# Quads 0 and 1 of the first batch stacked by selection products on TensorE, and another order for the first stage

**Trace summary.** The page is one execution under the profiler, slowest core; times in us unless marked ns, Lnnn a source line. Parts: engine busy times, 40 slices in busy tenths (PEclk is TensorE's granted clock), DMA queues, the critical chain, the costliest instruction groups (busy, mean ns, idle before and its releaser), DMA issues.

```text
span 326.6 us, 6053 instructions; the slowest of 8 cores (322.7 to 326.6 us)
## 1 busy us (share of the span) xinstructions
PE 271.6 (83%) x2365; PEld 135.9 (42%) x2365; DVE 202.5 (62%) x336; ACT 141.1 (43%) x203; POOL 68.9 (21%) x96
## 2 busy tenths in 40 slices
PE   0497522997999799997979969989899989999895
PEld 0135110242333253332323322323688935888642
DVE  4589895377788578796857956738166470344400
ACT  0020011444778665885777757877612102111100
POOL 2040711021352132444310350014123000000000
PEclk9999555599999999999979998999999999999999
DMA  5568997214467776379965754332121100000000
GB/s 141 176 176 245 304 269 283 81 32 165 142 179 225 230 223 206 111 197 265 291 194 190 197 191 144 122 92 69 46 71 49 49 2 32 35 0 2 0 32 34
DMA packets 32408, 44.84 MB, mean 137 GB/s; under 512 B 5790, under 2 KB 23142, under 8 KB 32380
## 3 DMA queue, kind: packets, MB, share of 16 engines
q1 hardware_dynamic: 24292, 27.23, 26.8%
q0 software_dynamic: 4864, 14.13, 15.6%
q10 hardware_dynamic: 3224, 3.10, 3.0%
HBM read 17.35 MB, written 2.51 MB: 61 GB/s over the span
## 4 chain that ended last, share of the span: by engine, by line
PE 58%; DMA 11%; DVE 10%; SPq 7%; ACT 6%; issue 5%; ACTq 2%; POOL 0%; DVEq 0%; POOLq 0%
PE ps_j L1024 12%; PE ps_u L1139 9%; PE ps_g L1139 9%; PE ps_d L1151 9%; DMA spread<-words 7%; PE ps_o L1067 6%; PE ps_s L1032 4%; SPq L360 4%; PE ps_t L1032 4%; PE ps_s L1012 4%; ACT probs L647 3%; DVE onehot L795 3%; DMA lut_b<-lut 3%; ACTq L360 2%; DVE mx L785 2%
## 5 line engine op out<-in xcount | busy, mean ns | idle before, releaser
L785 DVE TENSOR_REDUCE mx<-ps_s 128x2 f32<-128x1024 f32 x64 | 77.4, 1220 | 40.7 <-PE ps_s L1032 40.7
L1024 PE MATMUL ps_j<-onehot,diag 128*32 128x512 fp8e4 (+1 forms) x1056 | 71.8, 393 | 10.3 <-DVE onehot L795 6.7
L647 ACT ACTIVATE probs<-ps_t 128x1024 f32<-128x1024 f32 x64 | 65.4, 1023 | 32.8 <-PE ps_t L1032 32.0
L795 DVE TENSOR_SCALAR onehot<-spread,bits 128x1024 uint32<-128x1024 uint32 (+1 forms) x66 | 49.8, 764 | 6.7 <-PE ps_j L1024 6.7
L652 ACT ACTIVATE w<-ps_j 128x512 f16<-128x512 f32 (+1 forms) x66 | 39.0, 591 | 14.5 <-PE ps_j L1024 13.7
L1032 PE MATMUL ps_s<-ks,qs 64*128 64x512 f32 x128 | 35.4, 552 | 11.6 <-DVE mx L785 9.2
L1024 PEld LDWEIGHTS ps_j<-onehot,diag 128*32 128x32 f16 x1056 | 23.2, 97 | 47.7 <-issue 17.4
L501 POOL DMA_DIRECT2D idx_sb<-idx x33 | 21.5, 652 | 98.4 <-ACT words L376 94.3
L1032 PE MATMUL ps_t<-qs,ks 64*128 64x512 f32 x128 | 30.1, 467 | 12.2 <-DMA qs<-mt 8.0
L1067 PE MATMUL ps_o<-probs,vt 128*17 128x512 f32 x256 | 35.0, 622 | 0.3
L376 ACT ACTIVATE words<-idx_sb 128x512 uint16<-128x512 int32 (+1 forms) x33 | 20.4, 619 | 33.7 <-DMA spread<-words 20.3
(11 more groups left out here) (112 smaller groups left out, 188.2 us busy)
## 6 DMA issues: line engine op xcount, KB each, us to landing
spread<-words SPq DMA_DIRECT2D x112, 128.0 KB, 2.9
idx_sb<-idx POOLq DMA_DIRECT2D x32, 256.0 KB, 3.7
ks<-kp SPq DMA_DIRECT2D x18, 128.0 KB, 3.4
qs<-qp SPq DMA_DIRECT2D x18, 128.0 KB, 2.9
spread<-words ACTq DMA_DIRECT2D x16, 128.0 KB, 6.0
xn<-x SPq DMA_DIRECT2D x2, 512.0 KB, 6.8
cm<-ctx SPq DMA_DIRECT2D x2, 512.0 KB, 9.6
qs<-mask_rows POOLq DMA_DIRECT2D x8, 128.0 KB, 4.2
```

Of the source, the lines that this page charges most:

```text
L647: act.activation(probs[:, g % 2, 2 * pp:2 * pp + 2, :], ps_t[:], ACT.Exp, scale=0.25).then_inc(exp_done, 1)
L785: dve.tensor_reduce(mx[:, s % 2, col:16:8], place_of(("step", b, n)), X, ALU.max).then_inc(ring_out, 1)
L795: ins = dve.tensor_scalar(onehot[:, k % 2, t, :, 0:n], half, (3, 1)[t], bits16[:].bitcast(U32), (ALU.logical_shift_left, ALU.logical_shift ...
L1024: ins = pe.matmul(ps_j[Q * g:Q * g + Q, 0:wide], diag[:, part, e, :], ones[:, e // 2:2 * wide:2], start=e == 0, stop=e == LQ - 1)
```

**Starting point.**

| what | value |
|---|---|
| median of three timed runs | 329.45 us (327.94 to 329.69) |
| the profiled execution's own time | 328.37 us |
| span of its slowest core, shown here | 326.6 us |
| spans of the eight cores | 322.7 to 326.6 us |
| busy: TensorE, VectorE, ScalarE, GpSimd | 83%, 62%, 43%, 21% of the span |
| DMA packets of the core | 44.84 MB, mean 137 GB/s |
| transfers ks<-kp (a slot of a stack) | 128.0 KB each, median 3.4 us from issue to landing |
| exponential of a turn, 128x1024 on ScalarE | mean 1023 ns |

**Computes.**

```python
def _L0_xattn_ref(target, source, target_mask, source_mask, Wq, bq, Wk, bk, Wv, bv):
    q = jnp.einsum('oc,bct->bot', Wq, target) + bq[None, :, None]
    k = jnp.einsum('oc,bcs->bos', Wk, source) + bk[None, :, None]
    v = jnp.einsum('oc,bcs->bos', Wv, source) + bv[None, :, None]
    q, k, v = (a.reshape(b, 16, 16, -1) for a in (q, k, v))        # 16 heads of 16 rows
    dot = jnp.einsum('bhdt,bhds->bhts', q, k) / math.sqrt(16)
    mask = target_mask[:, :, :, None] * source_mask[:, :, None, :]
    dot = mask * dot - (1.0 - mask) * 1000000.0
    amap = jax.nn.softmax(dot, axis=-1) * mask
    return jnp.einsum('bhts,bhds->bhdt', amap, v).reshape(b, 256, t)

def _L0_ffn_ref(x, lut, gate_idx, up_idx, down_idx):               # weights are lut[idx], 16 values
    h = jax.nn.silu(x @ lut[gate_idx].T) * (x @ lut[up_idx].T)
    return h @ lut[down_idx].T

x = x + _L0_xattn_ref(_layernorm(x), ctx, mask, mask, ...)         # x, ctx (16, 256, 512) float32
x = x + _L0_ffn_ref(_layernorm(x), lut, gate_idx, up_idx, down_idx)
```

**Modification.** Quads 0 and 1 of batch item 0 are stacked by TensorE: products with 0/1 selection matrices (`sel`, `msel`, built on GpSimd) place the parts of q and k, and those of the mask, in PSUM, from where ScalarE copies them to `qs` and `ks`. Quads 2 and 3, and batch item 1, still use DMA. Besides, the weights of q and k are loaded in halves, in another order; 32 products with zeros are put ahead of the first projection; the mask parts are made on all partitions; ScalarE takes over the raising of the parts; the first eight steps come before the turns, the other eight in the first five turns; one group of one-hot tiles instead of two is made before the turns; loads of x and ctx of batch item 1 come behind the words and maxima; and the spreading of the first words goes from ScalarE's queue to SyncE's.

The diff, cut to its core (left out are new tiles and semaphores, helpers that name the place and the parts of an entry, and the same operations under new names):

```diff
 QPART = (0, 0, 1)
-KPART = (0, 1, 0)
+KPART = (1, 0, 0)
+SEL2, SEL1, MSEL = 8, 528, 1056
+SEL_AT = {"q": (SEL2, SEL1 - 4), "k": (SEL2 - 2, SEL1)}
+WARM = 32
...
+FIRST_STEPS = ((8,), (9,), (10, 11), (12, 13), (14, 15))
+NEXT_JOBS = {4: "v", 7: "q", 9: "k", 19: "v", 23: "q", 25: "k"}
...
 def first_entries():
 
-    steps = [("step", 0, n) for n in range(LEAD)]
-    return [("mask", 0, 0), ("k", 0, 0), ("q", 0, 0), ("v", 0, 0)] + steps[0:9] + [("max", 0, 0)] + steps[9:]
+    steps = [("step", 0, n) for n in range(QTURNS)]
+    stacks = [(name, 0, s) for s in range(2) for name in ("ks", "qs")]
+    return [("mask", 0, 0), ("k", 0, 0), ("q", 0, 0)] + stacks[0:2] + steps + [("max", 0, 0)] + stacks[2:4]
 
 
 def entries_of(b, m):
 
     last = b == B - 1
     made = []
-    if m + LEAD < TURNS:
+    if b == 0 and m < len(FIRST_STEPS):
+        made += [("step", b, n) for n in FIRST_STEPS[m]]
+    elif m + LEAD < TURNS:
...
-HELD = [("k", 0, 1), ("q", 0, 1), ("v", 0, 1)]
+HELD = [("k", 0, 1), ("q", 0, 1), ("v", 0, 0), ("v", 0, 1)]
 RING = FIRST + [e for b in range(B) for m in range(TURNS) for e in entries_of(b, m)]
 PLACE = {e: i for i, e in enumerate(RING)}
+BY_ACT = [e for e in RING if e[0] in ("ks", "qs")]
+BY_DVE = [e for e in RING if e[0] not in ("ks", "qs")]
...
-    return LOOK_TURN[2 * k - 3] + 1 + t
+    return LOOK_TURN[2 * k - 3] + 1 + t if k > 1 else t
...
-            sp.dma_start(num[0:B, 0, :], mask.rearrange("b o t -> b (o t)")).then_inc(mask_in, 16)
             load_rows(0)
-            sp.dma_start(lut_b[:, 0, :], lut.to_broadcast([P, LUT])).then_inc(small_in, 16)
-            sp.dma_start(mask_sq[:], mask.rearrange("b o (j p) -> (b o j) p", p=P)).then_inc(mask_sq_in, 16)
             load_context(0, 0)
-            for s in range(4):
-                stack(0, s, 0)
+            sp.wait_ge(mparts_rdy, 1)
+            sp.wait_ge(blank_out, 16)
+            for b in range(B):
+                sp.dma_start(mask_rows[b, 1, :, :].rearrange("(h j) t -> h j t", j=D)[:, 14:16, :],
+                             mz[4:6, :].unsqueeze(1).to_broadcast([2, 2, T])).then_inc(mrow_out, 16)
+            for side in range(2):
+                for j in range(MASKS):
+                    at = 32 * (2 * side + (QMASK, KMASK)[side][j])
+                    sp.dma_start(mask_rows[:, side, j:2 * D:D, :],
+                                 mz[at:at + B, :].unsqueeze(1).to_broadcast([B, 2, T])).then_inc(mrow_out, 16)
+            for k in range(REPS):
+                spread_words(sp, k)
+            max_rows(0, 0, 0)
+            sp.wait_ge(hold_done, 2)
+            load_rows(1)
+            stack(0, 2, 0)
             sp.wait_ge(hold_done, len(HELD))
-            load_rows(1)
-            sp.wait_ge(ring_done, PLACE[("v", 0, 0)] + 1)
             load_context(1, 1)
...
-                    if turn == 0 and b > 0:
+                    if turn == 2 * (1 - b):
...
-            pool.memset(probs[:, 0, 0, :], 0.0).then_inc(blank_rdy, 1)
-            pool.wait_ge(blank_rdy, 1)
-            pool.dma_start(mask_rows.rearrange("b s j t -> (b s j) t"), probs[:, 0, 0, :]).then_inc(blank_out, 16)
-            pool.memset(vt[:, :, :, :, :, D:DW], 1.0).then_inc(ones_rdy, 1)
+            pool.memset(zero[:, 0, :], 0.0).then_inc(blank_rdy, 1)
+            pool.wait_ge(ones_set, 1)
+            for b in range(B):
+                pool.dma_start(num[b:P:32, 0, :], mask[b, :, :].to_broadcast([4, T])).then_inc(mask_in, 16)
             pool.memset(ident[:], 0.0).then_inc(ident_rdy, 1)
             pool.wait_ge(ident_rdy, 1)
             pool.affine_select(out=ident[:], in_=ident[:], compare_op=ALU.not_equal, fill=1.0, base=0,
                                pattern=[[-1, P]], channel_multiplier=1).then_inc(ident_rdy, 1)
+            pool.dma_start(mask_sq[:], mask.rearrange("b o (j p) -> (b o j) p", p=P)).then_inc(mask_sq_in, 16)
+            pool.memset(sel, 0.0).then_inc(sel_rdy, 1)
+            pool.wait_ge(sel_rdy, 1)
+            pool.wait_ge(ident_rdy, 2)
+            for base, slot in ((SEL2, 0), (SEL2, 1), (SEL1, 0)):
+                pool.tensor_copy(sel[:, base:base + 4 * P].rearrange("p (x s c) -> p x s c", s=SLOTS + 1, c=2)[:, :, slot, :].bitcast(F32R),
+                                 ident[:].rearrange("p (x c) -> p x c", c=2)).then_inc(sel_rdy, 1)
+            slot3 = msel.rearrange("p o (h d s) -> p o h d s", h=2, s=SLOTS + 1)
+            for side, rows, row in ((0, slice(0, 2), 0), (0, slice(2, 4), 32), (1, slice(0, 4, 2), 64),
+                                    (1, slice(1, 4, 2), 96), (1, slice(14, 16), 2)):
+                pool.tensor_copy(slot3[:, side, :, rows, SLOTS].bitcast(F32R),
+                                 ident[:, row:row + 1].unsqueeze(2).to_broadcast([P, 2, 2])).then_inc(sel_rdy, 1)
+            pool.memset(vt[:, :, :, :, :, D:DW], 1.0).then_inc(ones_rdy, 1)
...
             pool.wait_ge(half_rdy, 1)
             inv_std(0)
-            for k in range(IDXS):
+            pool.wait_ge(ctx_in, 16)
+            pool.dma_start(mask_rows.rearrange("b s j t -> (b s j) t"), zero[:, 0, :]).then_inc(blank_out, 16)
+            for k in range(5):
                 load_indices(k)
             pool.wait_ge(mrow_out, 16 * (2 * MASKS + B))
-            spread_mask(pool, 0, 0)
-            for k in range(IDXS, 5):
+            for s in (2, 3):
+                spread_mask(pool, 0, s)
+            for k in range(5, FIRST_GROUPS + IDXS):
                 load_indices(k)
-            for s in range(1, 4):
-                spread_mask(pool, 0, s)
             mask_values(0, 0, 0)
             mask_values(0, 0, 1)
-            for k in range(5, FIRST_GROUPS + IDXS):
-                load_indices(k)
...
+            def load_weight(name, half):
+
+                w_sb, of = {"q": (wq_sb, wq), "k": (wk_sb, wk)}[name]
+                cols = slice(half * P, (half + 1) * P)
+                act.dma_start(w_sb[:, :, cols], of[:, cols].rearrange("(p k) o -> p k o", p=P)
+                              ).then_inc(weight_in[(name, half)], 16)
+
+            def copy_high(e, cuts):
+
+                act.wait_ge(hi_rdy, cuts + 1)
+                act.activation(parts_of(*e)[:, 0, :].bitcast(F32R), rows_of(*e)[:, 0, :], ACT.Copy).then_inc(hi_out, 1)
+
+            def take_stack(e):
+
+                name, _, s = e
+                filled(act, e)
+                act.activation({"ks": ks, "qs": qs}[name][:, s // 2, 2 * (s % 2):2 * (s % 2) + 2, :].bitcast(F32R),
+                               place_of(e), ACT.Copy).then_inc(ring_act, 1)
+
+            act.dma_start(lut_b[:, 0, :], lut.to_broadcast([P, LUT])).then_inc(small_in, 16)
+            load_weight("q", 0)
+            load_weight("k", 0)
             act.dma_start(b_sb[:, 0:2], bq).then_inc(bias_in, 16)
             act.dma_start(b_sb[:, 2:4], bk).then_inc(bias_in, 16)
-            act.dma_start(wv_sb[:], wv.rearrange("(p k) o -> p k o", p=P)).then_inc(weight_in["v"], 16)
+            act.wait_ge(half_rdy, 1)
+            act.activation(lt[:, 7:8], mhalf[:, 0:1], ACT.Exp)
+            act.wait_ge(rows_in, 16)
+            load_weight("k", 1)
+            load_weight("q", 1)
+            act.dma_start(wv_sb[:], wv.rearrange("(p k) o -> p k o", p=P)).then_inc(wv_in, 16)
             act.dma_start(bv_b[:], bv.to_broadcast([P, C])).then_inc(bv_in, 16)
-            act.wait_ge(blank_out, 16)
-            act.wait_ge(blank_ones, 1)
-            for b in range(B):
-                act.dma_start(mask_rows[b, 1, :, :].rearrange("(h j) t -> h j t", j=D)[:, 14:16, :],
-                              probs[0:2, 1, 0:2, :]).then_inc(mrow_out, 16)
-            for side in range(2):
-                act.wait_ge(mparts_rdy, side + 1)
-                for j in range(MASKS):
-                    part = (QMASK, KMASK)[side][j]
-                    act.dma_start(mask_rows[:, side, j:2 * D:D, :],
-                                  (o_sb, probs[:, 1, 2:4, :])[side][0:B, part, :].unsqueeze(1)
-                                  .to_broadcast([B, 2, T])).then_inc(mrow_out, 16)
 
             def body(b, par, last=False):
                 for m in range(TURNS):
@@ -653,21 +725,30 @@
                                        ACT.Copy).then_inc(look_out, 1)
                     if not last and m - 1 in NEXT_JOBS and NEXT_JOBS[m - 1] in "qk":
                         which = "qk".index(NEXT_JOBS[m - 1])
-                        raise_part((qp, kp)[which], ("qk"[which], b + 1, m // (TURNS // 2)))
+                        raise_part(("qk"[which], b + 1, m // (TURNS // 2)))
                     for k in range(FIRST_GROUPS, GROUPS):
                         if words_turn(k) == b * TURNS + m:
                             make_words(act, k)
 
-            act.wait_ge(mem_rdy, 1)
-            for k in range(FIRST_GROUPS):
+            act.wait_ge(mlow_rdy, 1)
+            act.activation(mz.bitcast(F32R), num[:, 1, :], ACT.Copy).then_inc(mparts_rdy, 1)
+            raise_part(("k", 0, 0))
+            copy_high(("k", 0, 0), 0)
```

(159 more changed lines are left out.)

111 lines of the change are left out of this document (56 added, 55 removed).

**Outcome.** The edit saved 1.0% of the run time.

The kernel after takes 327.9 us (median of 16 runs, 324.76 to 335.64), the kernel before on the same occasions 330.76 us (16 runs, 327.94 to 337.62). The ratio is 0.990 with a 95% interval of 0.987 to 0.993: 1.0% faster, about 3.3 us. The profiled execution took 325.88 us, against 328.37 us before. Medians and ranges hold executions in which one die ran at a lower clock; ratios leave those out.

A forecast was written before the change was run, and what follows sets the result against it. DMA was taken to bound the kernel up to the first exponential at 55.4 us. A first turn 10 us earlier, less 3 to 4 us given back, made minus 6 to 7 us: 322.5 us, 8 in 10 between 314 and 329.

The forecast's parts named there:

- 2.0 MB less stacking by DMA: Stretch before the first turn: 12 transfers of 128 KB and four mask spreads leave DMA, worth 6.9 us at 303 GB/s.
- First term: Ahead of the turns: less DMA traffic and maxima sent before the second item's loads open the first turn 10 us earlier.
- the rows go out near 38 us: First stage: eight maxima take 9 to 10 us, their rows leave near 38 us and land near 42.
- a projection at a warmer clock: TensorE's projection in the first stage: a warmer clock saves about 2 us.
- Stacking by products: First stage: about as long as the 4.4 us from the issue at 23.8 us to the first step before.
- Second term: First five turns: eight steps fall there rather than five, so 3 to 4 us of the earlier start are lost.
- three more maxima: VectorE in the first five turns: about 1.14 us each, 3.4 us on top of turns that already took 21.9 us.
- The rival that stayed away: GpSimd's longer list before the deviation and mask rows delays spreads on SyncE's queue: 333 us; slower by over 0.5%: chance 0.10.

**Why the prediction was right in its direction and wrong in its size.**

Forecast were 322.5 us, 7 us below the 329.45 us of before; measured is a ratio of 0.990, 3.3 us. The direction and the means were right: the first turn starts sooner because the first stage waits less on DMA. The sum was 10 us of head start at the first turn, less 3 to 4 us given back in the first turns. Times below are means of eight cores in one profiled execution of each kernel, unless a core is named.

**The main cause.** The gain is a first turn that opens 6.2 us earlier (first product at 46.7 us instead of 52.9), of which 4.7 us are left at the ninth turn. It is half of the forecast because this head start is 6.2 us and not 10. With 6.2 in the place of 10 the forecast's own sum gives 2 to 3 us.

**Where the head start came from.** The forecast put it down to 2.0 MB less stacking by DMA and to the loads of the second item moved behind the maxima. The order alone does much. With nothing but the order changed in the old kernel, maxima ahead of the loads, statistics and v projection later, the first product came at 46.7 to 47.0 us, as early as with the whole change, and the ratio was 0.995 (0.991 to 1.000), about half of the gain. There the words still came late: the first exponential started at 52.5 to 52.8 us, where it starts at 47.4 with the whole change and at 54.2 before. Whether the words gain by fewer bytes, or by the move of their spreads from ScalarE's queue to SyncE's, was not separated. That bytes can do it is shown: with 16 transfers of 128 KB, that nobody waits for, put into the new kernel on GpSimd's queue, the rows of the maxima left 9.8 us later and the kernel was 1.9% slower than the old one (0.5 to 3.3%). Transfers of one queue hold up those of another here: the 16 issues of the word spreads, with the waits between them, spanned 25.07 us instead of 13.63, and one spread landed 11.2 us after its issue. The Trainium skill, "DMA: Bandwidth & Descriptors", section "Queues, rings and completion order", says that each DMA engine goes round between the queues that it has work for; the trace agrees in so far as the spreads were slowed by transfers of GpSimd's queue.

**First term, "the first turn 10 us earlier": too large, 6.2 us.** The step that failed is "the rows go out near 38 us". They went out at 41.6 us. The forecast had the parts of q ready about 2 us sooner than before, by a projection at a warmer clock; they were ready 3.1 us later.

| us, means of eight cores | before | after |
|---|---|---|
| x normalised | 16.36 | 17.68 |
| VectorE takes up the first rows of k | 17.36 | 20.43 |
| parts of q ready | 22.48 | 25.55 |
| first step | 27.29 | 29.39 |
| eighth maximum done | 37.38 | 40.23 |
| rows of the maxima sent | 44.50 | 41.64 |
| rows landed | 52.86 | 44.25 |
| first product of the turns | 52.90 | 46.73 |

The delay is in VectorE's list. The normalised x comes 1.3 us later, and between it and the rows of k stand 1.8 us more work: the change also moves the making of the table's weights (lines 926 to 931 of the new kernel), that came behind the maxima, ahead of these rows. The same steps before, on the slowest core:

```profile
18.32 0.75 DVE L756 SCALAR_TENSOR_TENSOR kp<-ps_s,b_sb,mb 128x512 f32<-128x512 f32 x1
...
22.99 0.69 DVE L381 TENSOR_TENSOR qp<-qp 128x512 f32<-128x512 f32 x1
...
28.18 0.50 PE L1032 MATMUL ps_s<-ks,qs 64*128 64x512 f32 x2
```

On the slowest core after, VectorE takes up the rows of k at 20.89 us and the parts of q are ready at 26.00. The q projection is no faster (3.75 us), since TensorE idles for 5.48 us ahead of it; but keeping TensorE busy up to it made it 1.96 us long and moved nothing, because VectorE's list stood in front. That putting the weights back behind the maxima would bring the rows forward is read from the trace, not tested. Stacking by products took as long as forecast: 4.4 us from the parts of q to the first step on the slowest core.

Behind the maxima more was won than forecast, and not all of it was used. The rows land 2.6 us after they are sent, where the forecast had 4 and the old kernel took 8.4. But then the first product comes 2.5 us behind the landing: TensorE still works through its own list, the selection products of quad 1 and a v projection. In the old kernel it started at once.

**Second term, "part is given back", 3 to 4 us: about right in the sum, by two larger effects that the forecast did not have.** Of the lead of 6.2 us, 3.7 are left at the sixth turn and 4.7 at the ninth: 1.5 to 2.5 us are given back.

One effect helps the new kernel. On the slowest core the old one still ran its first turns at a granted clock of 0.50 (54 to 62 us); the new one has 1.00 from 46.4 to 58.5 us.

The other costs it. The step from the fifth to the sixth turn takes 11.4 us instead of 2.9. Part of that is moved work, above all the v projection of the next item, that came ahead of the fourth turn before and now comes behind the opening of the fifth. Before, on the slowest core, with the opening of the fifth and sixth turn:

```profile
66.34 2.05 PE L1007 MATMUL ps_s<-wv_sb,cm 128*128 128x128 f32 x16
...
70.07 0.40 PE L1032 MATMUL ps_t<-qs,ks 64*128 64x512 f32 x2
...
72.97 0.50 PE L1032 MATMUL ps_t<-qs,ks 64*128 64x512 f32 x2
```

The rest is VectorE. It has eight maxima in five turns instead of five (12.10 of 12.10 us busy from 46.4 to 58.5 us on the slowest core), with the statistics of the next item in front of the last of them (1.8 us). TensorE waits 3.1 us for it and goes on at half clock (3.79 us for a projection that takes 2.05 at full clock). The Trainium skill, "TensorE: Matmul & The Clock Gate", Part 1, states that TensorE's clock falls to 1.2 GHz after it has idled; the trace agrees, 0.67 of full from 58.5 to 69 us behind the wait. With all eight maxima shortened the wait was 1.2 us, the clock stayed at 1.00 and the step took 6.6 us: so of the 8.5 us by which it grew, 4.8 are the longer wait and the clock.

The forecast priced three more maxima as VectorE's time alone, 3.4 us. With three of the eight shortened, turn 9 opened 2.5 us sooner and the ratio to the kernel before was 0.973 (0.969 to 0.978) instead of 0.990, which is 5.6 us; the price lies in this range. With all eight shortened turn 9 opened 3.9 us sooner and the ratio was 0.970 (0.950 to 0.989). As the old kernel has five of these eight maxima in the same turns, and was not run with them shortened, this is what VectorE's work there costs the new kernel, not what the change alone lost.

**The sum.** A lead of 6.2 us at the first turn, 3.7 at the sixth, 4.7 at the ninth, and 4.8 us in the mean span of the cores of the profiled executions (320.0 against 324.8 us): nothing changes behind the ninth turn, as forecast. The timed runs give 3.3 us. The profiled execution of after was one of the quickest: over the eleven executions that the ratio rests on the mean span is 321.5 us, 3.3 us below the 324.8 us.

**The rival that stayed away.** GpSimd's longer list, ahead of the inverse deviation and the mask rows, was the forecast's way to 333 us. It held up nothing that showed: on the slowest core the inverse deviation begins at 16.00 us, 0.15 us behind the variance that it needs, and the first spread of words is issued at 28.33 us, 0.1 us behind its words.

**What to carry to other kernels.**

When a stage is made to start sooner, look at what the in-order engines have on their lists in its first turns: work that was moved there to shorten the start is paid where those engines are fullest, and an idle time of TensorE behind it can be paid twice, in waiting and in clock. The same holds ahead of the first turn: small operations put in front of the chain on VectorE's list, and products put in front of the first turn on TensorE's, took back here a part of what the faster transfers had won. The order of a DMA queue (what is waited for ahead of what is only needed later) is worth trying before transfers are replaced by computation: here it gave about half of the gain for five moved lines. And a warm-up that ends before the chain's real start, or in front of an operation that isn't on the chain, bought nothing here.

**What the runs showed of the hardware that was not expected.**

With the DMA engines at 99% the issue of a transfer itself became slow: with the 16 extra transfers the word spreads on SyncE's queue, 0.6 to 0.7 us each at first, took up to 2.44 us to issue, and one landed 11.2 us after its issue (in the kernel after the median is 4.6 us from 20 to 60 us). From 30 to 40 us the engines moved 219 GB/s instead of 282.

TensorE's clock fell or held behind waits of the same length. Ahead of the v projection, which takes 2.05 us at full clock, three kernels that differ only in how many maxima are shortened show this: behind waits of 1.2 us it took 2.05 us on all eight cores; behind 2.1 us it took 2.05 us on three cores and 2.62 to 3.19 us on five; behind 3.1 us it took 3.49 to 3.79 us on all eight. So the length of the wait alone does not tell what follows.
